# Expert matrices padded with zeros to full tiles, and four written orders rearranged, in a two-layer decoder kernel

## The edit

**Padding.** The host pads w1 and w3 to 768 columns and w2 to 768 rows, with zeros. Every hidden tile is then 128 wide; `mg.2` and `md` lose their special cases on PE, ScalarE (one tanh for two) and VectorE (two instructions for four). The weights of an expert are 2304 KB in three transfers, for 2112 KB in four.

**Orders.** The four texts hold the same steps as before in another sequence and with other banks; on PE the number of steps stays 1001. Line numbers are some 20 lower in the changed kernel (PE's products 1273 become 1252).

The diff, without most of the four texts; of PE's text the lines on the ternary layer of batch 3 and on the tail are left in.

```diff
 F = 704
 FT = -(-F // P)
-FR = F - (FT - 1) * P
+FP = FT * P
...
-2:o.y6@7 3:quant@2 2:p.y7@50 4:qkv0.r6@1 2:o.y7@4 4:s.a2@0632 2:outy@47 4:qkv0.r7@1 3:tf@6 3:ffn@0 4:qkv0.v0@6 4:s.a4@4527 4:qkv0.v1@6 4:qkv0.v2@3
...
-mg.0.7@2 mg.1.7@3 mg.2.7@0 md.7@4 mx.8@6 mx.9@3 mg.0.8@7 mg.1.8@3 mg.2.8@2 mg.0.9@1 mx.10@0 mg.1.9@7 md.8@4 mg.2.9@3 mg.0.10@2 mx.11@5 mg.1.10@1 md.9@4
-mg.2.10@5 mg.0.11@0 mx.12@6 mg.1.11@1 md.10@7 mg.2.11@5 mg.0.12@6 mx.13@0 mg.1.12@7 md.11@2 mg.2.12@4 mg.0.13@3 mx.14@0 mg.1.13@7 mg.2.13@6 md.12@3
-md.13@4 mg.0.14@6 mg.1.14@1 mg.2.14@3 mx.15@6 mg.0.15@0 mg.1.15@3 mg.2.15@2 md.14@1 md.15@3
...
+2:o.y6@5 3:quant@0 2:p.y7@54 4:qkv0.r6@1 2:o.y7@5 4:s.a2@0623 2:outy@45 4:qkv0.r7@1 4:qkv0.v0@0 3:tf@3 4:qkv0.v1@2 3:ffn@0 4:qkv0.v2@3 4:s.a4@2740
...
+md.6@1 mg.0.7@6 mg.1.7@1 mg.2.7@3 md.7@7 mx.8@6 mx.9@3 mg.0.8@1 mg.1.8@4 mg.2.8@6 mg.0.9@3 mg.1.9@4 md.8@5 mx.10@3 mg.2.9@0 mg.0.10@3 mx.11@7 md.9@2
+mg.1.10@5 mg.2.10@1 mg.0.11@3 mg.1.11@2 md.10@4 mx.12@7 mg.2.11@5 mg.0.12@4 mg.1.12@6 md.11@0 mx.13@4 mg.2.12@5 mg.0.13@4 md.12@7 mx.14@1 mg.1.13@0
+mg.2.13@4 mg.0.14@3 mx.15@1 mg.1.14@2 md.13@1 mg.2.14@2 mg.0.15@0 mg.1.15@7 mg.2.15@3 md.14@5 md.15@2
 """
 ACT_ORDER = """
...
         wk = w_area[:, 10240:12288].rearrange("p (k n) -> p k n", k=KT)
         wv = w_area[:, 12288:14336].rearrange("p (k n) -> p k n", k=KT)
         wo = w_area[:, 14336:16384].rearrange("p (k n) -> p k n", k=HP)
-        EW = 2 * KT * F + FT * D
-        w1 = [w_area[:, i * EW:i * EW + KT * F].rearrange("p (k n) -> p k n", k=KT) for i in range(MOE_SLOTS)]
-        w3 = [w_area[:, i * EW + KT * F:i * EW + 2 * KT * F].rearrange("p (k n) -> p k n", k=KT) for i in range(MOE_SLOTS)]
-        w2 = [w_area[:, i * EW + 2 * KT * F:(i + 1) * EW].rearrange("p (k n) -> p k n", k=FT) for i in range(MOE_SLOTS)]
+        EW = 2 * KT * FP + FT * D
+        w1 = [w_area[:, i * EW:i * EW + KT * FP].rearrange("p (k n) -> p k n", k=KT) for i in range(MOE_SLOTS)]
+        w3 = [w_area[:, i * EW + KT * FP:i * EW + 2 * KT * FP].rearrange("p (k n) -> p k n", k=KT) for i in range(MOE_SLOTS)]
+        w2 = [w_area[:, i * EW + 2 * KT * FP:(i + 1) * EW].rearrange("p (k n) -> p k n", k=FT) for i in range(MOE_SLOTS)]
         wqkv1 = sb("wqkv1", [P, KT, 3 * D])
         wout1 = sb("wout1", [P, KT, D])
         wqy = sb("wqy", [P, KT, D])
@@ -610,9 +610,6 @@
 
             return sum(MOE_SLOT[k] == MOE_SLOT[i] for k in MOE_LOADS if k <= i)
 
-        def width(j):
-            return P if j < FT - 1 else FR
-
         def tiles(part):
 
             return [2 * int(part), 2 * int(part) + 1]
@@ -635,11 +632,8 @@
         def expert_weights(sp, i):
 
             slot, e = MOE_SLOT[i], MOE_RUN[i][1]
-            main = (FT - 1) * P
-            for dst, src in ((w1[slot], w1_d), (w3[slot], w3_d)):
+            for dst, src in ((w1[slot], w1_d), (w3[slot], w3_d), (w2[slot], w2_d)):
                 sp.dma_start(dst, src[bass.ds(e, 1)].rearrange("o (k p) n -> p (o k) n", p=P)).then_inc(w_in[slot], 16)
-            sp.dma_start(w2[slot][:, 0:FT - 1, :], w2_d[bass.ds(e, 1), 0:main].rearrange("o (k p) n -> p (o k) n", p=P)).then_inc(w_in[slot], 16)
-            sp.dma_start(w2[slot][0:FR, FT - 1, :], w2_d[bass.ds(e, 1), main:F].rearrange("o p n -> p (o n)")).then_inc(w_in[slot], 16)
 
         def passed(eng):
 
@@ -964,11 +958,7 @@
                             emptied(act, before[0], kind, str(before[1]))
                         b, done = filled(act, n, kind, part)
                         gate = halves(b)[:, :, 0, :]
-                        if part == "2":
-                            nc.scalar.activation(sg[k % 2][:, 0, :], gate[:, 0, :], ACT.Tanh, scale=0.5)
-                            nc.scalar.activation(sg[k % 2][0:FR, 1, :], gate[0:FR, 1, :], ACT.Tanh, scale=0.5).then_inc(moe_tanh, 1)
-                        else:
-                            nc.scalar.activation(sg[k % 2][:, :, :], gate, ACT.Tanh, scale=0.5).then_inc(moe_tanh, 1)
+                        nc.scalar.activation(sg[k % 2][:, :, :], gate, ACT.Tanh, scale=0.5).then_inc(moe_tanh, 1)
                     if stage == "tp":
                         copy_out(n, stage, "out", oTT[h][:, :, :], "p (k n) -> p k n", k=KT)
 
@@ -1214,23 +1204,12 @@
                         done = drained[bank_of(n, kind, part)]
                         gate, up = halves(b)[:, :, 0, :], halves(b)[:, :, 1, :]
                         dve.wait_ge(moe_tanh, k + 1)
-                        if part == "2":
-                            nc.vector.scalar_tensor_tensor(out=sg[k % 2][:, 0, :], in0=sg[k % 2][:, 0, :], scalar=1.0, in1=gate[:, 0, :],
-                                                           op0=ALU.add, op1=ALU.mult)
-                            nc.vector.scalar_tensor_tensor(out=sg[k % 2][0:FR, 1, :], in0=sg[k % 2][0:FR, 1, :], scalar=1.0, in1=gate[0:FR, 1, :],
-                                                           op0=ALU.add, op1=ALU.mult).then_inc(moe_gate, 1)
-                            dve.wait_ge(moe_gate, k + 1)
-                            nc.vector.scalar_tensor_tensor(out=hT[h][:, FT - 2, :], in0=sg[k % 2][:, 0, :], scalar=0.5, in1=up[:, 0, :],
-                                                           op0=ALU.mult, op1=ALU.mult)
-                            nc.vector.scalar_tensor_tensor(out=hT[h][0:FR, FT - 1, :], in0=sg[k % 2][0:FR, 1, :], scalar=0.5, in1=up[0:FR, 1, :],
-                                                           op0=ALU.mult, op1=ALU.mult).then_inc(done, 1)
-                        else:
-                            j = tiles(part)[0]
-                            nc.vector.scalar_tensor_tensor(out=sg[k % 2][:, :, :], in0=sg[k % 2][:, :, :], scalar=1.0, in1=gate,
-                                                           op0=ALU.add, op1=ALU.mult).then_inc(moe_gate, 1)
-                            dve.wait_ge(moe_gate, k + 1)
-                            nc.vector.scalar_tensor_tensor(out=hT[h][:, j:j + 2, :], in0=sg[k % 2][:, :, :], scalar=0.5, in1=up,
-                                                           op0=ALU.mult, op1=ALU.mult).then_inc(done, 1)
+                        j = tiles(part)[0]
+                        nc.vector.scalar_tensor_tensor(out=sg[k % 2][:, :, :], in0=sg[k % 2][:, :, :], scalar=1.0, in1=gate,
+                                                       op0=ALU.add, op1=ALU.mult).then_inc(moe_gate, 1)
+                        dve.wait_ge(moe_gate, k + 1)
+                        nc.vector.scalar_tensor_tensor(out=hT[h][:, j:j + 2, :], in0=sg[k % 2][:, :, :], scalar=0.5, in1=up,
+                                                       op0=ALU.mult, op1=ALU.mult).then_inc(done, 1)
                     if stage == "md":
                         b, done = filled(dve, n, stage, "out")
                         nc.vector.tensor_tensor(xe[n % TOKEN_SLOTS], b[:, 0:D], xe[n % TOKEN_SLOTS], ALU.add).then_inc(done, 1)
@@ -1428,17 +1407,17 @@
 
                         slot = MOE_SLOT[n]
                         if part == "0":
-                            pe.wait_ge(w_in[slot], 64 * slot_loads(n))
+                            pe.wait_ge(w_in[slot], 48 * slot_loads(n))
                         b, done = claim(pe, n, kind, part, [("mx", "out")] if part == "0" else [])
                         for c, j in enumerate(tiles(part)):
                             for s, wx in enumerate((w1[slot], w3[slot])):
-                                out = halves(b)[0:width(j), c, s, :]
-                                last = product(out, [(wx[:, kt, j * P:j * P + width(j)], xeT[h][:, kt, :]) for kt in range(KT)])
+                                out = halves(b)[:, c, s, :]
+                                last = product(out, [(wx[:, kt, tok(j)], xeT[h][:, kt, :]) for kt in range(KT)])
                         last.then_inc(done, 1)
                     if stage == "md":
                         slot = MOE_SLOT[n]
                         b, done = claim(pe, n, stage, "out", [("mg", str(p)) for p in range(3)])
-                        product(b[:, 0:D], [(hT[h][0:width(j), j, :], w2[slot][0:width(j), j, :]) for j in range(FT)]).then_inc(done, 1)
+                        product(b[:, 0:D], [(hT[h][:, j, :], w2[slot][:, j, :]) for j in range(FT)]).then_inc(done, 1)
                     if stage == "tf":
                         pe.wait_ge(qn_ready, n + 1)
                         b, done = claim(pe, n, stage, "out")
@@ -1580,7 +1559,8 @@
         "wqy": arr("L1_xattn_Wq").T, "bqy": columns(arr("L1_xattn_bq")),
         "wky": arr("L1_xattn_Wk").T, "bky": columns(arr("L1_xattn_bk")),
         "wvy": arr("L1_xattn_Wv").T, "bvy": arr("L1_xattn_bv"),
-        "w1": arr("L1_ffn_w1"), "w3": arr("L1_ffn_w3"), "w2": arr("L1_ffn_w2"),
+        **{w: np.pad(arr(f"L1_ffn_{w}"), ((0, 0), (0, 0), (0, FP - F))) for w in ("w1", "w3")},
+        "w2": np.pad(arr("L1_ffn_w2"), ((0, 0), (0, FP - F), (0, 0))),
     }
     for name, a in shape_constants().items():
```

318 lines of the change are left out of this document (159 added, 159 removed).

## The computation

```python
gate = jnp.einsum("becd,edf->becf", x, w1)     # w1, w3: 8 experts, 256 x 704
up = jnp.einsum("becd,edf->becf", x, w3)
h = jax.nn.silu(gate) * up
out = jnp.einsum("becf,efd->becd", h, w2)      # w2: 8 experts, 704 x 256
```

## Where the time went without the edit

| | us |
|---|---|
| median of 3 runs | 1340.95 |
| lowest, highest | 1340.91, 1347.63 |
| the profiled execution | 1341.51 |
| its span, from first to last instruction | 1339.7 |
| PE busy | 1285.6 |
| VectorE busy | 861.7 |
| ScalarE busy | 683.1 |
| GpSimd busy | 390.1 |

### Profiler output for the unedited kernel

How to read it: one execution, slowest core, us unless ns; L and a number is a source line. 1 busy time by engine, 2 the same in 40 slices (tenths; PEclk the granted TensorE clock), 3 DMA queues, 4 the chain that set the end, 5 groups by cost and what they waited for, 6 DMA issues and landing times.

```text
span 1339.7 us, 27349 instructions
## 1 busy us (share of the span) xinstructions
PE 1285.6 (96%) x10024; PEld 966.1 (72%) x10024; DVE 861.7 (64%) x2790; ACT 683.1 (51%) x2010; POOL 390.1 (29%) x548
## 2 busy tenths in 40 slices
PE   8999999998999999999999899999999999999997
PEld 6776676767776676867676677767675776787786
DVE  5746757695568747694677647684668557656443
ACT  3437517663575537572665447562665358317111
POOL 5415215232332234142333234142423142010000
PEclk9999999999999999999999999999999999999999
DMA  9100000000000000000000000000002012154183
GB/s 345 52 1 2 1 1 13 2 17 1 13 2 8 11 12 1 2 17 13 1 2 17 2 12 1 2 17 13 1 1 82 1 61 79 35 192 150 36 258 114
DMA packets 38932, 53.32 MB, mean 40 GB/s; under 512 B 4560, under 2 KB 29456, under 8 KB 38800
## 3 DMA queue, kind: packets, MB, share of 16 engines
q1 hardware_dynamic: 38800, 51.57, 11.8%
HBM read 47.37 MB, written 4.19 MB: 38 GB/s over the span
## 4 chain that ended last, share of the span: by engine, by line
PE 88%; DVE 7%; issue 1%; DMA 1%; ACT 1%; SPq 1%; POOL 0%; DVEq 0%; POOLq 0%; ACTq 0%
PE bank L1273 50%; PE bank L1388 11%; PE bank L1409 7%; PE bank L1348 5%; PE bank L1361 3%; PE bank L1371 3%; PE bank L1403 2%; PE bank L1267 2%; DVE p_ring L1118 1%; PE bank L1490 1%; PE bank L1504 1%; PE bank L1476 1%; DVE o_area L1198 1%; DMA w_area<-in_w 1%; PE bank L1496 1%
## 5 line engine op out<-in xcount | busy, mean ns | idle before, releaser
L1273 PE MATMUL bank<-xT,w_area 128*128 128x256 f32 (+2 forms) x1536 | 285.0, 332 | 5.4 <-ACT xT L872 4.7
L818 POOL TENSOR_SCALAR p_ring<-p_ring,rowinv 128x128 f32<-128x128 f32 (+1 forms) x256 | 201.8, 799 | 302.0 <-DVE rowinv L1130 302.0
L932 ACT ACTIVATE pt_area<-bank 128x512 f32<-128x512 f32 (+1 forms) x384 | 192.8, 560 | 148.8 <-PE bank L1388 148.3
L1273 PEld LDWEIGHTS bank<-xT,w_area 128*128 128x128 f32 (+1 forms) x1536 | 228.7, 187 | 40.2 <-issue 14.8
L1388 PE MATMUL bank<-ident_s,p_ring 128*128 128x128 f32 x1408 | 190.4, 278 | 4.7 <-DVE negmax L1118 1.8
L1388 PEld LDWEIGHTS bank<-ident_s,p_ring 128*128 128x128 f32 x1408 | 155.7, 141 | 48.6 <-issue 38.9
L1273 PE MATMUL bank<-w_area,o_area 128*128 128x256 f32 x704 | 161.2, 383 | 3.5 <-DVE o_area L1144 1.8
L1273 PEld LDWEIGHTS bank<-w_area,o_area 128*128 128x128 f32 x704 | 130.2, 190 | 27.4 <-issue 10.6
L919 ACT ACTIVATE p_ring<-bank,negmax 128x256 f32<-128x256 f32 x256 | 117.8, 484 | 36.2 <-DVE negmax L1108 36.2
L917 ACT ACTIVATE p_ring<-p_ring,negmax 128x128 f32<-128x128 f32 (+1 forms) x256 | 112.8, 447 | 34.7 <-DVE negmax L1118 34.4
L854 POOL TENSOR_SCALAR var_e<-mv 128x2 f32<-128x2 f32 x40 | 9.1, 227 | 400.4 <-DVE mv L1031 400.4
(11 more groups left out here) (153 smaller groups left out, 1882.7 us busy)
## 6 DMA issues: line engine op xcount, KB each, us to landing
w_area<-in_w SPq DMA_DIRECT2D x26, 704.0 KB, 5.7
w_area<-in_w SPq DMA_DIRECT2D x13, 640.0 KB, 6.9
w_area<-in_wqkv SPq DMA_DIRECT2D x6, 512.0 KB, 6.6
x<-in_x SPq DMA_DIRECT2D x8, 256.0 KB, 2.7
r<-in_ctx SPq DMA_DIRECT2D x8, 256.0 KB, 2.9
...
```

Source lines behind the costliest of these rows:

```text
L818: last = nc.gpsimd.tensor_scalar(p_ring[:, p, i, 0, 0:keys], p_ring[:, p, i, 0, 0:keys], rowinv[:, c, i, 0:1], None, ALU.mult)
L932: nc.scalar.activation(pt[:, slot, i, 0:cols], b[:, 0:cols], ACT.Copy).then_inc(done, 1)
L1273: last = mm(out, lhsT, rhs, start=(i == 0), stop=(i == len(pairs) - 1))
```

## Timing with the edit

Run time went down by 0.54%.

The changed kernel takes 1335.24 us (median of 4 runs, 1333.57 to 1337.72) against 1341.18 for the kernel before in the same comparison; the ratio is 0.9946, with a 95% interval of 0.9922 to 0.9970. That is 4 to 10.5 us faster, 7.2 by the ratio. The prediction said 1329.7, a gain of 11.3, with 1320 to 1338 as its range: the direction was right and the range holds the time, but the gain is somewhat more than half of what was forecast. The time lies outside the forecast's own case (1325 to 1334) and in the first rival's 1334 to 1341, where the lists give back part of what the padding brings.

A forecast was written before the change was run, and what follows sets the result against it. PE bounds the kernel, busy 1285.6 of 1339.7 us and 88% of the chain. From 1341.51, experts' padding with loads -8.6 and new lists -2.7 give 1330.2, less 0.56: 1329.7 us, range 1320 to 1338.

The forecast's parts named there:

- the forecast's own case: Whole kernel: padding and new lists both gain, time 1325 to 1334 us; chance 0.54.
- the first rival: Whole kernel: lists give back what the padding gains, an order term of +2 to +8, 1334 to 1341 us; chance 0.22.
- Part (a): Padding in expert runs among attention, before PE's last value product: 4.7 us, 3.6 left beside attention's own shape changes.
- Part (b): md.6, mg.2.7 and md.7: padding gains nothing, since a 16.2 us chain runs past PE there.
- Part (c): Experts 8 to 15, back to back in the tail: padding gains 8 x 0.71 = 5.7 us.
- The rival of cheaper half tiles: Experts' products on PE: half tiles are cheaper in themselves, so padding adds 10.7 us, time 1349.7; chance 0.02.
- the stage costs: Half tiles in the experts' mg.2 and md on PE: 0.42 and 0.29 us a run, read as changing tile shape.
- the small term: Tail's expert loads, 9.1% larger: PE's waits for weights go from 1.4 to 2.1 us, +0.7.
- The bound of +2.2: Tail's weight waits at worst: three expert runs wait 1.2 us each, 3.6 against 1.4.
- one new kind is seen: Against lists giving back: six named waits shrink, one new kind appears, VectorE's reciprocals ahead of the second rotary.
- The listed gains: New lists: named waits at ffn, context, tl.q, p.a5 and t1 in several batches shrink, -4.5 us in all.
- the loss of 1.8 for the rotary: VectorE, six batches: reciprocals ahead of the second rotary wait for exponentials and delay tl.q, 0.3 us a batch.

The follow-up runs named there:

- run 10: Not a follow-up kernel: one of the kernel's 16 expert runs, in the tail; its md starts at 1287.72 us in the changed kernel.
- run 11: Not a follow-up kernel: one of the kernel's 16 expert runs, in the tail; its md starts at 1295.89 us in the changed kernel.

## Afterwards

### Why the prediction was right, and where it was not

**Padding on PE: right in mechanism and size.** Part (a) was 3.6 (4.7 less five times 0.2 is 3.7) and measured 3.5. Part (b), the chain past PE that takes up anything gained there, held: from the transposes of outy to the second token transpose it is 15.7 us after (1245.93 to 1261.65) and 15.8 before (1245.11 to 1260.91; the rows of before):

```profile
1245.11 1.06 PE L1504 MATMUL bank<-ident_s,v_area 128*128 128x128 f32 x8 [0.51 <-DVE v_area L1149]
...
1260.91 0.44 PE L1425 MATMUL bank<-ident_s,x 128*128 128x128 f32 x2 [0.40 <-DMA x<-x_by_expert]
```

Part (c), 5.7 less 0.7 for the loads, was 5.0 and came to 4.5 (78.8 to 74.3). The rival of cheaper half tiles did not show in the experts: the half-high md took 2.78 us where the full one took 2.60. The rule behind that rival, up to 2x where a dimension is at most 64, is that of the Trainium skill's "TensorEngine Tiling (Array Packing)", section Theoretical Speedup; the experts' rows do not bear it out, those of the cross attention do (0.12 against 0.216 us a record). So the prediction's "In this trace no half tile is faster than a full one" goes too far: it read the products of the experts and not the attention's.

One of the prediction's signs of being wrong came up: PE's busy time fell by 6.2 us, less than the 8 below which the stage costs were not to be the half tiles'. The rows by shape speak against that reading: the groups that hold the experts' products took 258.4 us before (151.4 + 78.5 + 17.4 + 11.1) and take 248.0 now (157.4 + 90.6), 10.4 less, and the padded kernel with the old texts is 8.4 below in all. Of the 4.2 us between 10.4 and 6.2, up to 3.4 are the granted clock, whose falls cost up to 5.1 us in this profile and up to 1.7 in the one before (estimates of the last section). The tail's runs take 8.2 us each (md of run 10 starts at 1287.72, that of run 11 at 1295.89), no longer 8.9.

**Padding on the loads: the places right, the sign of the small term wrong.** The waits for weights were counted at 2.1 and came to 1.1, below the 1.4 of before; they stand at runs 11, 13 and 14, as forecast, with 0.26, 0.44 and 0.37 us for 1.2, 0.6 and 0.3. The bound of +2.2 was reached (3.7 in all) by the old order of md with padded weights: the new order of the tail, which the prediction used only to count PE's work between a load and its use, was what kept the loads ahead. Its worth was in the lists' account nowhere. (The two bounds of the experts' sum come out of their own terms as -10.2 and -5.3, where -10.5 and -5.5 are given; nothing rests on that.)

**The lists: -2.7 forecast, some 2 us lost.** The failed step is the swap of the two norms on VectorE. The sum has it at one place, as a gain: t1 of batch 1, whose tokens "now stand ahead of those behind outy: -0.8". At that place it came true: 0.81 us of wait went, for 0.19 at the context of batch 2. But the new list puts nz behind n1 beside batches 5, 6 and 7 too, and there the prediction put it at nothing. It counted what n1 gains and did not follow what n1 is moved past: nz has a reader on SP, the four stores and, behind them, the context load into the same tile; PE's transposes of the context wait for that, 2.16 us at batch 5, 0.88 at batch 6 and 0.49 at batch 7. The "one new kind is seen", said of waits, was wrong for the same reason: three hops, VectorE to SP to a transfer to PE, were left out. At batches 3 and 4 nz stood behind n1 before as well; why the context comes 0.30 and 0.57 late there now was not followed. With nz first everywhere, 4.4 us of waits went at the context and 3.0 came at t1. With the context early instead, the lists gave 3.8 (interval 2.0 to 5.5; the same move in the kernel before gave 0.8, -1.2 to 2.7), and the term would have been about right.

**The listed gains one by one.** ffn of batch 3 no longer waits: waits for L929 went from 2.3 us in three to 1.0 in two. t1 and ty together went from 4.2 in seven to 3.3 in six; the 2.6 of ty stayed, and t1 alone went from 1.6 to 0.7. tl.q waits no longer at batches 6 and 3 (1.21 and 0.55). Batch 7's context wait of 1.28 went to 0.49 and not to zero. Batch 0's p.a5 gained its 0.54, and a step soon behind it lost 0.65 (timeline of PE: p.a5 at 39.46 without a wait, the ternary weights' transposes at 43.34 with one), so hardly anything was left of 0.5.

Of the loss of 1.8 for the rotary one wait of 0.40 on VectorE is seen. The prediction's sign for it, growing waits at tl.q in batches 2 to 5, came half: 0.27 to 0.82 in batch 2 and none to 0.56 in batch 4, but 0.55 to none in 3 and 1.07 to 0.27 in 5; with the rotary put back 0.82 and 0.55 stayed, so the rotary was not their cause. The wait at tl.q of batch 1, 1.67 us, was not counted: the move of tl.q ahead of p.a5 has no term in the prediction.

**The total.** -8.6 and -2.7 were forecast. The padding with the tail's order measured -9.4, and the rest of the lists is what is left to -7.2 by the ratio, some +2. The range held the time because the padding's term was right and the range reached into the rival; the lists' term had the wrong sign. That is the rival "the lists give back what the padding gains", at the lower end of its order term of +2 to +8.
